# Last node stage of a two-layer graph network: ScalarE applies two of three norms, the first norm's scale and bias move into weights, its residual into TensorE's sums, and the steps are written out

### What does this kernel compute?

```python
def _layernorm(x, axis=-1, eps=1e-05):
    m = jnp.mean(x, axis=axis, keepdims=True)
    v = jnp.var(x, axis=axis, keepdims=True)
    return (x - m) / jnp.sqrt(v + eps)

# second layer, end (agg: alpha-weighted sums over the edges of a node)
conv = agg.reshape(n, D) + x @ Wskip + bskip
h = _ln(conv + x, g1, b1)
ffn = jax.nn.gelu(h @ Wf1 + bf1, approximate=False) @ Wf2 + bf2
return _ln(ffn + h, g2, b2)
...
x = _layernorm(x + _L0_gnn_ref(...), axis=-1)
x = _layernorm(x + _L1_gnn_ref(x, ...), axis=-1)
return x
```

### What was edited?

- First norm: ScalarE writes `n1 = y1 * rstd + shift` with `shift = -mean * rstd` (VectorE makes `shift` for all nine columns in one instruction). The scale `g1` is multiplied once into `wf1`, and `b1` goes once through `wf1` into `bf1`.
- The residual `h` of the perceptron comes from TensorE: a fifth matmul per block adds the transposed `n1` times a diagonal of `g1` to `p_o`; `b1 + bf2` is added by VectorE in the sum `y2`.
- Last norm: ScalarE writes `res` from `y3`.
- A one-column dummy Sqrt stands ahead of each turn's wait on ScalarE.
- All turns are written out; `y1`, `n1`, `y3`, `act1`, `rstd` and `shift` are double-buffered and the transposed block has three buffers; the first norm's lead goes from 2 turns to 3. In each turn the orders of the instructions on VectorE, ScalarE and TensorE change as below.

```diff
         @block.vector
-            def step(s, p):
...
+            dve.wait_ge(col_in, 32)
+            nc.vector.tensor_scalar(diag[:, :], k.ident[:, :], g1_col[:, 0:1], None, ALU.mult).then_inc(made, 1)
+            dve.wait_ge(bias_mm, chunks)
+            nc.vector.tensor_scalar(k.wf1[:, :], k.wf1[:, :], g1_col[:, 0:1], None, ALU.mult).then_inc(made, 1)
+            nc.vector.tensor_tensor(bf1[:, :], k.bf1[:, :], p_t[:, 0:chunks], ALU.add).then_inc(made, 1)
...
+            for s in range(-3, steps + 1):
+                j, i, last = s + 3, s % 2, None
...
                 if has(s, 0, steps):
                     dve.wait_ge(o_mm, s + 1)
-                    nc.vector.tensor_tensor(y2[:, :, :], hb[:, p, :, :], p_o[p][:, :, :], ALU.add).then_inc(y2_done, 1)
+                    nc.vector.tensor_tensor(y2[:, :, :], p_o[s % NBLK][:, :, :], b1f2[:, :].unsqueeze(1).to_broadcast([P, NBLK, D]), ALU.add).then_inc(y2_done, 1)
+                if has(s, 3, steps):
+                    dve.wait_ge(rec_done, j + 1)
+                    nc.vector.tensor_tensor(conv[:, :, :].rearrange("p b (h c) -> p b h c", h=H), agg[:, j % NBLK, :, :, 0:C],
+                                            rec[:, :, :].unsqueeze(3).to_broadcast([P, NBLK, H, C]), ALU.mult).then_inc(conv_done, 1)
+                if has(s, -1, steps):
+                    statistics(2, s - 1, y3[:, (s - 1) % 2, :, :], y3_done)
+                if has(s, 3, steps):
...
+                    nc.vector.tensor_tensor(y1[:, j % 2, :, :], conv[:, :, :], skip[:, j % NBLK, :, :], ALU.add).then_inc(y1_done, 1)
                 if has(s, 0, steps):
+                    statistics(1, s, y2, y2_done)
+                if has(s, -1, steps):
+                    last = moments(2, s - 1)
+                if has(s, 3, steps):
+                    statistics(0, j, y1[:, j % 2, :, :], y1_done)
+                if has(s, 0, steps):
+                    last = moments(1, s)
+                if has(s, 3, steps):
+                    last = moments(0, j)
+                last.then_inc(mv_done, 1)
...
+                nc.vector.reciprocal(rstd[:, i, :], std[:, :]).then_inc(rstd_done, 1)
+                dve.wait_ge(rstd_done, turns(s))
+                nc.vector.scalar_tensor_tensor(out=shift[:, i, :], in0=mv[:, :, 0], scalar=-1.0, in1=rstd[:, i, :],
+                                               op0=ALU.mult, op1=ALU.mult).then_inc(shift_done, 1)
...
+        @block.scalar
+        def _(act):
+            act.wait_ge(made, 5)
+            for s in range(-3, steps + 1):
+                i = s % 2
+
+                nc.scalar.activation(warm[:, :], k.eps[:, :], ACT.Sqrt, bias=k.eps[:, 0:1])
...
+                act.wait_ge(mv_done, turns(s))
+                nc.scalar.activation(std[:, :], mv[:, :, 1], ACT.Sqrt, bias=k.eps[:, 0:1]).then_inc(std_done, 1)
+                if has(s, 2, steps):
+                    j = s + 2
+                    if j >= NBLK:
+                        act.wait_ge(o_mm, j - NBLK + 1)
+                    act.wait_ge(t_mm, j + 1)
+                    nc.scalar.copy(nt[:, j % NBLK, :], p_t[:, :]).then_inc(nt_done, 1)
+                act.wait_ge(shift_done, turns(s))
+                if has(s, 3, steps):
+                    j = s + 3
...
+                    for b in range(NBLK):
+                        last = nc.scalar.activation(n1[:, j % 2, b, :], y1[:, j % 2, b, :], ACT.Identity, bias=shift[:, i, b:b + 1], scale=rstd[:, i, b:b + 1])
+                    last.then_inc(n1_done, 1)
...
+                        last = nc.scalar.activation(res[:, j % NBLK, b, :], y3[:, j % 2, b, :], ACT.Identity, bias=shift[:, i, c:c + 1], scale=rstd[:, i, c:c + 1])
+                    last.then_inc(res_done, 1)
+                if has(s, 2, steps):
+                    j = s + 2
...
+                    for f in range(chunks):
+                        act.wait_ge(f_mm, chunks * j + f + 1)
+                        nc.scalar.activation(act1[:, j % 2, f, :], p_f[f][:, :], ACT.Gelu, bias=bf1[:, f:f + 1]).then_inc(act_done, 1)
 
         @block.tensor
...
+            for s in range(-3, steps):
+                if has(s, 2, steps):
+                    j = s + 2
+                    pe.wait_ge(nt_done, j + 1)
+                    for f in range(chunks):
+                        if j > 0:
+                            pe.wait_ge(act_done, chunks * (j - 1) + f + 1)
+                        nc.tensor.matmul(p_f[f][:, :], k.wf1[:, f * P:(f + 1) * P], nt[:, j % NBLK, :], start=True, stop=True).then_inc(f_mm, 1)
                 if has(s, 1, steps):
...
+                    pe.wait_ge(act_done, chunks * (j + 1))
                     for b in range(NBLK):
+                        at = slice(b * P, (b + 1) * P)
+                        for f in range(chunks):
+                            nc.tensor.matmul(p_o[j % NBLK][:, b, :], act1[:, j % 2, f, at], k.wf2[:, f, :], start=(f == 0), stop=False)
+                        last = nc.tensor.matmul(p_o[j % NBLK][:, b, :], nt[:, j % NBLK, at], diag[:, :], start=False, stop=True)
                     last.then_inc(o_mm, 1)
+                if has(s, 3, steps):
+                    j = s + 3
...
+                    pe.wait_ge(n1_done, j + 1)
                     for b in range(NBLK):
+                        last = nc.tensor.transpose(p_t[:, b * P:(b + 1) * P], n1[:, j % 2, b, :], k.ident[:, :])
                     last.then_inc(t_mm, 1)
```

More of the change, by code:

```diff
@@ L1487, in finish @@
 def finish(nc, st, k, agg1, node1, out):
+    steps = BLOCKS // NBLK
+    chunks = FF // P
     agg = st.sb("z_agg", [P, NBLK, NBLK, H, HC])
@@ L1492, in finish @@
     x1 = st.sb("z_x1", [P, NBLK, NBLK, D])
[L1493 to L1504, removed]
+    den, rec = st.sb("z_den", [P, NBLK, H]), st.sb("z_rec", [P, NBLK, H])
@@ L1505, in finish @@
+    conv, y1 = st.sb("z_conv", [P, NBLK, D]), st.sb("z_y1", [P, 2, NBLK, D])
+    n1 = st.sb("z_n1", [P, 2, NBLK, D])
+    nt = st.sb("z_nt", [P, NBLK, NBLK * P])
+    act1 = st.sb("z_act1", [P, 2, chunks, NBLK * P])
+    y2, t2 = st.sb("z_y2", [P, NBLK, D]), st.sb("z_t2", [P, NBLK, D])
+    xb, y3 = st.sb("z_xb", [P, NBLK, D]), st.sb("z_y3", [P, 2, NBLK, D])
     res = st.sb("z_res", [P, NBLK, NBLK, D])
-    b1f2 = st.sb("z_b1f2", [P, D])
-    less_bf2 = st.sb("z_less_bf2", [P, 1])
+    b1f2, diag = st.sb("z_b1f2", [P, D]), st.sb("z_diag", [P, D])
@@ L1508, in finish @@
+    g1_col, b1_col = st.sb("z_g1_col", [P, 1]), st.sb("z_b1_col", [P, 1])
+    bf1 = st.sb("z_bf1", [P, chunks])
     stats = [st.sb(f"z_stats{i}", [P, NBLK, 6]) for i in range(3)]
     mv = st.sb("z_mv", [P, 3 * NBLK, 2])
-    std = st.sb("z_std", [P, 3 * NBLK])
-    rstd = st.sb("z_rstd", [P, 3 * NBLK])
+    std, warm = st.sb("z_std", [P, 3 * NBLK]), st.sb("z_warm", [P, 1])
+    rstd, shift = st.sb("z_rstd", [P, 2, 3 * NBLK]), st.sb("z_shift", [P, 2, 3 * NBLK])
     p_t = st.ps("z_p_t", [P, NBLK * P])
-    p_f = [st.ps(f"z_p_f{i}", [P, NBLK * P]) for i in range(FF // P)]
+    p_f = [st.ps(f"z_p_f{i}", [P, NBLK * P]) for i in range(chunks)]
@@ L1514, in finish @@
     p_o = [st.ps(f"z_p_o{i}", [P, NBLK, D]) for i in range(NBLK)]
[L1515 to L1525, removed]
+    col_in = st.dma_sem("z_col_in")
+    loaded_a, loaded_x, stored = (st.ring_sems("z_" + n, NBLK) for n in ("loaded_a", "loaded_x", "stored"))
@@ new lines, in finish @@
+    made, bias_mm, sp_passed, passed = (st.sem("z_" + n) for n in ("made", "bias_mm", "sp_passed", "passed"))
+    den_done, rec_done, conv_done, y1_done, xb_done = (st.sem("z_" + n) for n in ("den_done", "rec_done", "conv_done", "y1_done", "xb_done"))
+    y2_done, t2_done, y3_done, n1_done, res_done = (st.sem("z_" + n) for n in ("y2_done", "t2_done", "y3_done", "n1_done", "res_done"))
+    stats_done = [st.sem(f"z_stats{i}_done") for i in range(3)]
+    mv_done, std_done, rstd_done, shift_done = (st.sem("z_" + n) for n in ("mv_done", "std_done", "rstd_done", "shift_done"))
@@ L1526, in finish @@
+    t_mm, nt_done, f_mm, act_done, o_mm = (st.sem("z_" + n) for n in ("t_mm", "nt_done", "f_mm", "act_done", "o_mm"))
     halves = node1.rearrange("(s b p) (a c) -> a s p b c", b=NBLK, p=P, a=2)
     def half_rows(a, j):
[L1529 to L1535, removed]
+        return halves[a, j:j + 1, :, :, :].rearrange("o p b c -> (o p) b c")
@@ L1537, in finish, with turns @@
+    def turns(s):
+        return s + 4
     with nc.Block() as block:
@@ L1540, in _ @@
         def _(sp):
-            def step(j, p):
-                if has(j, -NBLK, steps):
+            sp.dma_start(g1_col[:, :], k.g1_col).then_inc(col_in, 16)
+            sp.dma_start(b1_col[:, :], k.b1_col).then_inc(col_in, 16)
+            for j in range(steps):
+                p = j % NBLK
+                if j >= NBLK:
                     sp.wait_ge(y1_done, j - NBLK + 1)
@@ L1545, in step @@
                 sp.dma_start(skip[:, p, :, :], half_rows(0, j)).then_inc(loaded_a[p], 16)
[L1546 to L1552, removed]
+                i = j - 2
+                if i >= 0:
```

(179 more changed lines are left out.)

### Where does the old version spend its time?

The page is one execution under the profiler, slowest core; times in us unless marked ns, Lnnn a source line. Parts: engine busy times, 40 slices in busy tenths (PEclk is TensorE's granted clock), DMA queues, the critical chain, the costliest instruction groups (busy, mean ns, idle before and its releaser), DMA issues. The chain is left out here.

```text
span 8627.4 us, 297833 instructions
## 1 busy us (share of the span) xinstructions
PE 6998.1 (81%) x77340; PEld 5810.8 (67%) x77340; DVE 6142.3 (71%) x21689; ACT 4122.1 (48%) x12055; POOL 6038.1 (70%) x6509
## 2 busy tenths in 40 slices
PE   2666666677777777777699999999999999999966
PEld 2555555555566666655477777788888888888854
DVE  4444444444444444567688889999999999999977
ACT  0322233333333333356555556666666666666644
POOL 1777777777777777777477777777777777777600
PEclk6555555555555555568899999999999999999988
DMA  6333333333333333346555566666666666666622
GB/s 160 80 75 75 75 75 76 75 76 76 76 77 77 77 77 78 96 118 171 165 168 169 171 171 172 171 174 175 175 175 176 178 178 178 177 178 179 164 67 58
DMA packets 1271817, 1102.13 MB, mean 128 GB/s; under 512 B 542070, under 2 KB 1118214, under 8 KB 1271036
## 3 DMA queue, kind: packets, MB, share of 16 engines
q0 software_dynamic: 252992, 649.14, 27.8%
q1 hardware_dynamic: 949934, 427.60, 18.2%
q10 hardware_dynamic: 68750, 23.83, 1.1%
HBM read 916.07 MB, written 183.64 MB: 127 GB/s over the span
## 5 line engine op out<-in xcount | busy, mean ns | idle before, releaser
L591 POOL DMA_INDIRECT g_rows<-table,g_index x3136 | 2994.0, 955 | 1007.3 <-issue 888.9
L591 POOL DMA_INDIRECT e_rows<-kv_table,e_index x3136 | 2974.0, 948 | 953.8 <-issue 925.6
L678 PE MATMUL g_p_sum<-g_wgt,g_hot_f 128*128 128x136 f32 x7040 | 1855.4, 442 | 108.1 <-DVE g_wgt L1018 19.8
L678 PEld LDWEIGHTS g_p_sum<-g_wgt,g_hot_f 128*128 128x128 f32 x7040 | 1582.0, 320 | 331.4 <-DVE g_wgt L1018 318.2
L651 ACT CAST g_hot_f<-g_hot 128x512 f32<-128x512 bf16 x880 | 543.7, 618 | 2430.5 <-DVE g_hot L642 2424.5
L993 DVE TENSOR_TENSOR g_score<-g_rows,g_p_tgt 128x32 f32<-128x32 f32 x880 | 165.7, 188 | 1279.5 <-POOLq L81 1258.0
L659 PE MATMUL g_p_hot<-k_ident_b,g_hot 128*128 128x128 bf16 x3520 | 522.1, 302 | 661.2 <-DVE g_hot L642 657.6
L1409 PE MATMUL e_p_sum<-e_wgt,e_hot_f 128*128 128x136 f32 x7040 | 1012.8, 287 | 2.3 <-DVE e_wgt L1339 2.3
L1118 PEld LDWEIGHTS g_p_tgt<-g_tblk,g_hot_t 128*128 128x128 bf16 x10560 | 416.8, 107 | 709.4 <-issue 606.8
L1409 PEld LDWEIGHTS e_p_sum<-e_wgt,e_hot_f 128*128 128x128 f32 x7040 | 881.7, 191 | 2.6 <-issue 2.6
L1118 PE MATMUL g_p_tgt<-g_tblk,g_hot_t 128*128 128x8 bf16 x10560 | 423.8, 170 | 491.0 <-DVE g_score L993 487.7
(11 more groups left out here) (198 smaller groups left out, 14792.8 us busy)
## 6 DMA issues: line engine op xcount, KB each, us to landing
e_attr<-in_attr_t SPq DMA_DIRECT2D x880, 128.0 KB
e_qblk<-q_table SPq DMA_DIRECT2D x880, 96.0 KB
agg<-g_acc SPq DMA_DIRECT2D x880, 68.0 KB
agg<-e_acc SPq DMA_DIRECT2D x880, 68.0 KB
g_rows<-table,g_index POOLq DMA_INDIRECT x3136
e_rows<-kv_table,e_index POOLq DMA_INDIRECT x3136
g_cols<-in_dst_cols SPq DMA_DIRECT2D x880, 2.0 KB
g_tblk<-tgt SPq DMA_DIRECT2D x880, 6.0 KB
```

The costliest lines, as they stand in the source:

```text
L591: nc.gpsimd.indirect_dma_start(out=self.rows[:, (slot + 1) % RING, t, :], out_offset=None, in_=self.table, in_offset=bass.IndirectOffsetOn ...
L678: last = nc.tensor.matmul(u.p_sum[p % banks][:, :, :].rearrange("p h c -> p (h c)"), u.hot_f[:, p, t, :], u.wgt[:, p, t, :, :].rearrange(" ...
```

### How fast was the old version?

| | before |
|---|---|
| median of 3 runs | 8631.47 us (8626.24 to 8639.92) |
| profiled execution, its own time | 8629.06 us |
| its span | 8627.4 us |
| mean granted TensorE clock of that span | 0.765 |
| last stage, TensorE / VectorE / ScalarE busy, 8400 to 8500 us | 66.16 / 83.04 / 46.78 us |
| granted clock while `p_o` ran, 8310.67 to 8316.16 us | 0.50 |
| granted clock while `p_f` ran, 8317.47 to 8320.32 us | 1.00 |
| ScalarE table load for Sqrt, for Gelu | 1.28 us each, one each per step |
| ScalarE: square root of 9 values per node / copy of a transposed step | 0.30 us / 0.58 us |
| VectorE: one block (128x128) of one norm pass | 0.34 to 0.35 us |

### Did it help?

The kernel now needs 0.76% more time.

The change made the kernel slower by 0.8%: 8695.36 us (median of 4 runs, 8689.0 to 8704.92) against 8628.85 us before (median of 4), a ratio of 1.0076 with a 95% interval of 1.006 to 1.0091.

What follows compares the result with a forecast made beforehand. The prediction took a ring through TensorE, VectorE and ScalarE to bound the last stage: 5.8 + 2.85 + 3.70 + 2.0 = 14.4 us per step, 3.1 over 11.3, about 99 us over 32 steps plus a few: 8730 us, 8680 to 8785.

Steps and rivals of the forecast that it cites:

- The main cause: Last stage: TensorE's first matmul of s+2 precedes output sums of s+1, closing a ring of 14.4 us per step.
- The table loads and the norms: Last stage: both 1.28 us table loads leave the chain, and about 2.6 us of normalizing leaves VectorE.
- The half clock: TensorE in the last stage: bursts start at half clock after a longer idle stretch, adding 1.6 to 2.5 us per step.
- The first matmul with its clock loss and the sums: TensorE per last-stage step: 2.85 us first matmul, 3.70 us output sums, 2.0 us half clock; 8.55 us together.
- the new ring: Last-stage step at full clock throughout: 12.35 us, claimed still slower than the old 11.3 us.
- The mis-sized term: From output sums to first matmul: VectorE 4.65, std 0.30, copy 0.58, handovers 0.3 us; 5.8 us together.
- The sum over the steps: Last stage: 32 equal steps of 14.4 us, each 3.1 us longer than before, about 99 us more.
- The step before: Last-stage step before the change: 11.3 us, from 31.6 steps of output sums between 8243.5 and 8599.9.
- a few us at the start: Start of the last stage: a few us of loss added to the 99 us of the steps.
- The way in which it would have ended on the other side: Last stage: TensorE's sums run ahead, VectorE's 7.8 us per step sets the pace, about 8520 us; faster given 0.05.

### Why was the prediction right in direction and range, and where its sum was off?

The prediction said slower, 8730 us with a range of 8680 to 8785. The kernel took 8695.36 us against 8628.85 before.

**The main cause was named, and the runs show it.** After the change TensorE does, in each turn, the first matmul of a step two ahead and only then the output sums of the next step; the kernel before had the sums first. The first matmul needs ScalarE's copy, the copy stands behind the square root, the square root needs VectorE's moments of the step whose sums TensorE has just finished. So nothing overlaps: 3.9 us of VectorE, 0.8 us of ScalarE and handovers, 5.5 us of first matmul and 3.4 us of sums make a ring of 13.65 us. With these two pieces of TensorE's program exchanged, and nothing else, the kernel took 8526.5 us, 169 us less than the changed kernel and 1.3% less than the one before; a step fell to 8.02 us. The amount of work did not make the loss; its order did, by the ring and by the half clock that its idle stretch brought.

**The table loads and the norms did leave the path, as predicted, and it did not help.** Before, the chain of most steps ran through two table loads of 1.28 us. After, the dummy square root loads its table while ScalarE would wait anyway, and ScalarE still idles 4.44 us ahead of the true one. VectorE lost three passes of two norms and waits 7.00 us per step. Idle engines off the ring gave nothing back. With TensorE's two pieces exchanged both loads stood on the chain of a step again, 2.56 of its 8.02 us: the early load was free only while ScalarE had to wait. The Trainium skill, "ScalarE: Activation LUTs", section "Table sets: the hidden batching unit", says that cheap functions such as copy and identity are in every table set; the trace agrees, since only the Sqrt and the first Gelu of a step have a load ahead of them, although a copy and six Identity instructions stand between them. That is why norms on ScalarE cost no table load.

**The half clock was predicted, and was larger than its term.** The prediction added 2.0 us for a burst that starts at half clock. After 4.42 us of idling TensorE's granted clock was 0.50 (1.2 GHz) throughout the first matmul, which took 5.49 us where 2.85 us is its time at full clock: 2.64 us. With the idle stretch filled with useless matmuls the clock stayed at 1.00 (2.4 GHz) and the kernel took 8616.6 us, 79 us less than the changed kernel. The Trainium skill, "TensorE: Matmul & The Clock Gate", section "What's actually happening", says that the throttled clock is the default and that activity releases it; the trace agrees. The first matmul with its clock loss and the sums were put at 8.55 us together and took 8.91.

**One statement of the prediction failed:** that the new ring would be slower than the old step even at full clock throughout, at 12.35 us. With the idle stretch filled and the clock at 1.00 a step took 10.94 us, against 11.40 us before the change (where part of the sums ran at half clock too), and the kernel took 8616.6 us, 0.17% less than the one before. So in this kernel the ring alone is no loss; it becomes one by the half clock.

**The mis-sized term was the stretch between the sums and the first matmul**, put at 5.8 us and measured at 4.74 us (8453.35 to 8458.09). The forecast added the instructions' durations end to end: 4.65 us of VectorE, 0.30 + 0.58 us of ScalarE, 0.3 us of handovers. In the trace neighbours that do not depend on one another overlap: VectorE's sum starts at 8439.73 and lasts 0.56 us, yet conv starts at 8440.21, 0.08 us before its end, and so VectorE's whole stretch took 3.9 us from the first start to the last end. The copy starts at 8443.93, 0.09 us before the square root ends, and takes 0.46 us; the old one, which added a bias, took 0.58. The Trainium skill, "VectorE: DVE Perf Modes", section "The DRAIN you can't avoid", says that the next operation waits until the pipe is empty, but that one which is not held starts earlier; these rows show the second half of it.

**The sum over the steps was off too.** The forecast took 32 equal steps. In the last but one VectorE no longer had conv, `y1` and the first norm's statistics between its sum and the moments, so TensorE idled only 2.70 us ahead of the first matmul, which took 4.54 us, and the step took 10.9 us; the last has no first matmul in its ring and took 4.5 us. Together: 14.4 us times 32 is 461 us, measured 425 us; of the difference 0.75 us in each of 30 steps is 22 us and the last two steps are another 13 us. The step before was put at 11.3 us and was 11.40: the rows that it was read from hold 31 whole steps and one burst of sums, not 31.6 steps.

What was called a few us at the start was 8.5 us, and most of it is the same order: TensorE does the first matmuls of steps 0 and 1 before the output sums of step 0. From the last stage's first transfer to the first sum `y2` it took 19.4 us before and 27.9 us after; with TensorE's two pieces exchanged it took 21.5 us. The two columns that have to arrive, the bias through TensorE and the scaled weight hold back VectorE's first work of a step from 3.8 to 5.0 us after the first transfer. So the predicted loss in steps of 99 us came out as 60 us, and with the start as 69 us in the profile.

**The six added records per step cost what a fifth matmul costs, and a little clock.** Without them the kernel took 8662.8 us, 33 us less than the changed kernel, of which 0.73 us per step (23 us) is their own time. They make the loss larger and do not cause it.

**VectorE's order made the ring longer than it needed to be.** With conv, `y1` and the statistics of the other two norms put ahead of the wait for the sums, the kernel took 8597.1 us, 98 us less: VectorE idled 7 us at that wait, and did these 2.2 us of work behind it.

**The way in which it would have ended on the other side** was named, but its time came out near by luck. It was told as TensorE's sums running ahead of VectorE, which would then set the pace with 7.8 us per step, at about 8520 us. With TensorE's two pieces exchanged the kernel took 8526.5 us, but ScalarE set the pace, busy 7.83 of 8.02 us. VectorE was busy 6.73 us, and the rows gave it no 7.8 us either: its 83.04 us in 100 us before the change are about 9.5 us per step, and without the 2.6 us of norms about 6.9 us.

### What carries over to other kernels?

When a change moves work off the path, write down for each engine the order of its instructions in a turn and follow one value round until it returns: the sum along that ring, and not the busiest engine, is the step. On an engine that runs in order, put first what is ready already (here the sums, whose inputs had been ready since the turn before), and behind it what waits for a fresh result; likewise put nothing behind a wait that could stand ahead of it. A long idle stretch on TensorE can be paid twice, once as waiting and once as half clock in the work that follows: here 4.42 us of it cost 2.64 us more, while 1.19 us behind filling work cost none.

### What did the runs show of the hardware that was not expected?

- Added durations overstate a run of independent VectorE instructions: 4.65 us by the single rows, 3.9 us in the trace.
- An idle stretch of 4.42 us ahead of the first matmul left its whole 5.49 us at granted clock 0.50; one of 1.19 us, behind filling work, left 2.85 us at 1.00. The length of the stretch alone did not decide it. With VectorE's order changed the same 2.26 us was followed by 4.54 us at a mean clock of 0.62 in most steps and by 2.85 us at 1.00 in four of 32. Without the added matmuls the same 4.42 us was followed by 4.29, 5.25 and 5.49 us in turn, at a mean clock of 0.66, 0.53 and 0.50.
- ScalarE's norm of one 128x128 block shows as 478 ns, against 346 ns for a pass on VectorE; three in a row take 1.25 us (0.42 us each) on ScalarE and 0.88 us (0.29 us each) on VectorE.
